# Second edge convolution of a graph network: source nodes in 3 blocks and 9 groups, all eight one-hots on ScalarE

**Profiler page.** The page is one execution under the profiler, slowest core; times in us unless marked ns, Lnnn a source line. Parts: engine busy times, 40 slices in busy tenths (PEclk is TensorE's granted clock), DMA queues, the critical chain, the costliest instruction groups (busy, mean ns, idle before and its releaser), DMA issues.

```text
span 3991.2 us, 107346 instructions
## 1 busy us (share of the span) xinstructions
PE 3446.4 (86%) x29290; PEld 2896.2 (73%) x29291; DVE 3308.7 (83%) x6453; ACT 2902.0 (73%) x3881; POOL 2781.9 (70%) x2702
## 2 busy tenths in 40 slices
PE   3459999999999699999999996888886888878887
PEld 3438888888888577777777776888885777757775
DVE  6789999999999788888888887888876887768876
ACT  2139999999999599999999994555533566646665
POOL 4347777777777477777777765787754777657774
PEclk9989999999999899999999997887777999989999
DMA  6011111111111321111111111111101222222221
GB/s 81 28 14 24 26 24 24 24 24 24 24 24 26 21 29 31 29 31 31 29 31 29 31 30 28 32 32 32 32 19 28 45 44 42 37 35 45 43 41 29
DMA packets 284088, 125.43 MB, mean 31 GB/s; under 512 B 178942, under 2 KB 258770, under 8 KB 284054
## 3 DMA queue, kind: packets, MB, share of 16 engines
q1 hardware_dynamic: 186838, 89.52, 9.7%
q0 software_dynamic: 83104, 29.07, 8.5%
q10 hardware_dynamic: 14112, 6.43, 0.7%
HBM read 123.01 MB, written 1.78 MB: 31 GB/s over the span
## 4 chain that ended last, share of the span: by engine, by line
PE 37%; POOL 23%; issue 21%; DVE 10%; DMA 4%; DVEq 4%; POOLq 0%; ACT 0%; SPq 0%; ACTq 0%
POOL gb L463 17%; PE ps L769 10%; PE ps L785 10%; PE ps L891 6%; POOL gb L453 6%; PE ps L840 2%; PE ps L775 2%; PE ps L683 2%; PE ps L907 2%; DMA eat<-vtab 2%; DMA gb<-table,idx 1%; DVE oht L1428 1%; DVE rest L1038 1%; DVE xt L1158 1%; PE ps L903 1%
## 5 line engine op out<-in xcount | busy, mean ns | idle before, releaser
L463 POOL DMA_INDIRECT gb<-table,idx x1568 | 1618.0, 1032 | 565.1 <-issue 451.3
L453 POOL DMA_INDIRECT gb<-table,idx x1029 | 1077.1, 1047 | 500.2 <-issue 441.7
L769 PE MATMUL ps<-big,oh 128*128 128x290 f32 (+1 forms) x7840 | 1264.9, 308 | 1.7 <-DVE big L1198 1.7
L769 PEld LDWEIGHTS ps<-big,oh 128*128 128x128 f32 x7840 | 1071.3, 191 | 124.6 <-DVE big L1198 2.2
L785 PE MATMUL ps<-w,ht 128*128 128x320 f32 x3136 | 1008.5, 444 | 119.0 <-DVE xt L1158 106.5
L563 ACT ACTIVATE oh<-iota_f,src_n 128x640 fp32r<-128x640 f32 x1372 | 1024.7, 815 | 0.0
L566 ACT ACTIVATE oh<-oh,ones 128x2560 fp32r<-128x2560 f32 (+1 forms) x392 | 849.4, 2167 | 12.8
L785 PEld LDWEIGHTS ps<-w,ht 128*128 128x128 f32 x3136 | 556.5, 191 | 380.5 <-DVE xt L1158 176.4
L1158 DVE TENSOR_TENSOR xt<-ps,gb 128x640 f32<-128x640 f32 x784 | 642.0, 819 | 77.6 <-PE ps L785 25.9
L649 ACT ACTIVATE rest<-rest,dst_f x1220 | 382.9, 389 | 317.7 <-PE ps L907 265.9
L1166 DVE TENSOR_REDUCE msg<-xt 128x80 f32<-128x1280 f32 (+1 forms) x392 | 580.2, 1480 | 0.0
(11 more groups left out here) (226 smaller groups left out, 2897.0 us busy)
## 6 DMA issues: line engine op xcount, KB each, us to landing
gb<-table,idx POOLq DMA_INDIRECT x2597, 2.4
eat<-in_eat SPq DMA_DIRECT2D x196, 192.0 KB, 2.4
eat<-vtab SPq DMA_DIRECT2D x98, 160.0 KB
eat<-vtab SPq DMA_DIRECT2D x49, 288.0 KB
eat<-vtab SPq DMA_DIRECT2D x98, 128.0 KB
rest<-in_edge_attr ACTq DMA_DIRECT2D x98, 64.0 KB, 1.9
idx<-in_src SPq DMA_DIRECT2D x245, 4.0 KB
idx<-in_dst SPq DMA_DIRECT2D x196, 4.0 KB, 1.5
```

Of the source, the lines that this page charges most:

```text
L453: nc.gpsimd.indirect_dma_start(out=(gb if p == 2 else gr)[:, b, t, 0:tabw[p]], out_offset=None, in_=tabs[p], in_offset=bass.IndirectOffset ...
L463: nc.gpsimd.indirect_dma_start(out=gb[:, b, t, 0:tabw[p]], out_offset=None, in_=tabs[p], in_offset=bass.IndirectOffsetOnAxis(ap=idx[:, b, ...
L769: mm = nc.tensor.matmul(out, oh5[:, b, t, c * P:(c + 1) * P], big[:, b, t, 0:W], start=False, stop=False, skip_group_check=True)
```

**Old kernel.**

| | before |
|---|---|
| median time | 4000.78 us |
| profiled execution, span | 3991.2 us |
| busy in the span: TensorE, VectorE, ScalarE, GpSimd | 3446.4, 3308.7, 2902.0, 2781.9 us |
| busy in the 100 us from 1900, second convolution: the same four | 95.21, 86.45, 96.59, 76.55 us |
| granted TensorE clock in those 100 us | 1.00 |

**Reference program.**

```python
w = _edge_weights(edge_attr, fc1_w1, fc1_b1, fc1_w2, fc1_b2)   # (E, 320), two small matmuls
wa = w[:, :NS * NS].reshape(E, NS, NS)                         # NS, NV = 16, 4
wb = w[:, NS * NS:].reshape(E, NV, NS)
s = s0[dst]                                                    # node rows of the first convolution
v = v0[dst]
path_a = jnp.einsum('ei,eij->ej', s, wa)
path_b = jnp.einsum('eic,ec,eij->ej', v, sh1, wb) * float(1.0 / np.sqrt(3.0))
msg = (path_a + path_b) * float(1.0 / np.sqrt(NS + NV))
node1 = _seg_mean(msg, src, N)                                 # sum over the edges of each src, over the count
```

**Modification.** In the second convolution (l = 1) a node number is split into 3 blocks of 128 (384 places) and 9 groups. A one-hot has 384 places instead of 640; `big` has 9 x 32 = 288 numbers for each edge instead of 160; a tile takes 3 scatter matmuls of 288 columns instead of 5 of 160, each block in a PSUM bank of its own (0, 1 and 4). ScalarE makes the one-hots of all eight tiles, and VectorE's one at line 1235 falls away. Group and negated place for the new split are worked out by VectorE between the two convolutions, in three operations, and kept in two new tensors. The read-out after the second convolution goes block by block. The first convolution is unchanged. The core of the diff:

```diff
+NCL = [NC, 3]
+NHL = [NH, 9]
-AT = 7
+AT = [7, T]
+SBANK = [[0, 1, 2, 3, 4], [0, 1, 4]]
+LD = [2, 1]
...
-                    t0, t1 = 4 * h, min(4 * h + 4, AT)
+                    t0, t1 = 4 * h, min(4 * h + 4, AT[l])
+                    cw = NCL[l] * P
                     for t in range(t0, t1):
-                        nc.scalar.activation(oh5[:, b, t, :], iota_f[:, 0:CW], ACT.Abs,
-                                             bias=src_n[:, bass.ds(s, 1), t]).then_inc(a_abs[l], 1)
+                        nc.scalar.activation(oh5[:, b, t, 0:cw], iota_f[:, 0:cw], ACT.Abs,
+                                             bias=src_nl[l][:, bass.ds(s, 1), t]).then_inc(a_abs[l], 1)
...
-                    for c in range(NC):
-                        out = ps[:, c, 0:W] if l == 0 else ps[:, c // 3, (c % 3) * W:(c % 3 + 1) * W]
-                        mm = nc.tensor.matmul(out, oh5[:, b, t, c * P:(c + 1) * P], big[:, b, t, 0:W],
+                    for c in range(NCL[l]):
+                        mm = nc.tensor.matmul(ps[:, SBANK[l][c], 0:W], oh5[:, b, t, c * P:(c + 1) * P], big[:, b, t, 0:W],
                                               start=False, stop=False, skip_group_check=True)
...
-                    V.tensor_tensor(big[:, b, 4 * h:4 * h + 4, 0:NH * MP[l]].rearrange("p t (h f) -> p t h f", h=NH),
-                                    repeat(parts[l][:, b, 4 * h:4 * h + 4, :].bitcast(F32), 2, NH),
-                                    bc(oh_h[:, b, 4 * h:4 * h + 4, :], MP[l]), ALU.mult).then_inc(o_done[l], 1)
+                    V.tensor_tensor(big[:, b, 4 * h:4 * h + 4, 0:NHL[l] * MP[l]].rearrange("p t (h f) -> p t h f", h=NHL[l]),
+                                    repeat(parts[l][:, b, 4 * h:4 * h + 4, :].bitcast(F32), 2, NHL[l]),
+                                    bc(oh_l[l][:, b, 4 * h:4 * h + 4, :], MP[l]), ALU.mult).then_inc(o_done[l], 1)
...
-                    if not first:
-                        dve.wait_ge(sc_mm[l], s * T)
-                    V.tensor_scalar(oh5[:, b, AT, :], iota_f[:, 0:CW], src_v[:, bass.ds(s, 1), AT], None,
-                                    ALU.is_equal).then_inc(l_done[l], 1)
+                    if AT[l] < T:
+                        if not first:
+                            dve.wait_ge(sc_mm[l], s * T)
+                        V.tensor_scalar(oh5[:, b, AT[l], :], iota_f[:, 0:CW], src_v[:, bass.ds(s, 1), AT[l]], None,
+                                        ALU.is_equal).then_inc(l_done[l], 1)
...
+                    link(V.tensor_scalar(src_h1[:, :, :], src_f[:, :, :], 1.0 / cw1, 0.5 / cw1 - 0.5, ALU.mult, ALU.add))
+                    link(V.tensor_scalar(src_h1[:, :, :], src_h1[:, :, :], ROUND, -ROUND, ALU.add, ALU.add))
+                    V.scalar_tensor_tensor(out=src_n1[:, :, :], in0=src_h1[:, :, :], scalar=float(cw1),
+                                           in1=src_f[:, :, :], op0=ALU.mult, op1=ALU.subtract).then_inc(s_thirds, 1)
```

More of the change, by code:

```diff
@@ L31 @@
 EPS = 1e-5
+ROUND = 1.5 * 2.0 ** 23
 DUMP = NP_ - 1
@@ L59 @@
 assert N > (NB - 1) * P
+assert NCL[1] * NHL[1] >= NB
 assert PAIRS % 2 == 1 and NSUP % 2 == 0 and NSUP % R == 2 and EP >= E and NP_ > N
@@ L108, in build @@
         src_n = sb("src_n", [P, NSUP, T])
+        src_h1 = sb("src_h1", [P, NSUP, T])
+        src_n1 = sb("src_n1", [P, NSUP, T])
+        src_hl = [src_h, src_h1]
+        src_nl = [src_n, src_n1]
         rhat = sb("rhat", [P, NSUP, T, 3])
@@ L139, in build @@
         oh_h = sb("oh_h", [P, 2, T, NH])
+        oh_g = sb("oh_g", [P, 2, T, NHL[1]])
+        oh_l = [oh_h, oh_g]
         oh_e = sb("oh_e", [P, 2, TE, NH])
@@ L225, in build @@
         s_row = sem("s_row")
+        s_thirds = sem("s_thirds")
         s_rowv = sem("s_rowv")
@@ L559, in source_onehots @@
                 def source_onehots(s, b, h):
-                    t0, t1 = 4 * h, min(4 * h + 4, AT)
+                    t0, t1 = 4 * h, min(4 * h + 4, AT[l])
+                    cw = NCL[l] * P
                     for t in range(t0, t1):
-                        nc.scalar.activation(oh5[:, b, t, :], iota_f[:, 0:CW], ACT.Abs,
-                                             bias=src_n[:, bass.ds(s, 1), t]).then_inc(a_abs[l], 1)
-                    act.wait_ge(a_abs[l], s * AT + t1)
-                    nc.scalar.activation(oh5[:, b, t0:t1, :], oh5[:, b, t0:t1, :].bitcast(F32),
+                        nc.scalar.activation(oh5[:, b, t, 0:cw], iota_f[:, 0:cw], ACT.Abs,
+                                             bias=src_nl[l][:, bass.ds(s, 1), t]).then_inc(a_abs[l], 1)
+                    act.wait_ge(a_abs[l], s * AT[l] + t1)
+                    nc.scalar.activation(oh5[:, b, t0:t1, 0:cw], oh5[:, b, t0:t1, 0:cw].bitcast(F32),
                                          ACT.Relu, bias=ones[:, 0:1], scale=-1.0).then_inc(a_done[l], 1)
@@ L584, in _ @@
                 hidden(0, 0)
+                if l == 1:
+                    act.wait_ge(s_thirds, 1)
                 for b in range(2):
@@ L750, in _ @@
             for l in range(2):
-                W = NH * MP[l]
+                W = NHL[l] * MP[l]
                 if l == 0:
                     pe.wait_ge(s_node, 1)
-                for bk in range(5 if l == 0 else 2):
+                for bk in SBANK[l]:
                     zero_bank(bk)
@@ L764, in scatter_tile @@
                         pe.wait_ge(a_done[l], s * 2 + (t // 4 + 1))
-                    if t == AT:
+                    if t == AT[l]:
                         pe.wait_ge(l_done[l], s * 2 + 2)
-                    for c in range(NC):
-                        out = ps[:, c, 0:W] if l == 0 else ps[:, c // 3, (c % 3) * W:(c % 3 + 1) * W]
-                        mm = nc.tensor.matmul(out, oh5[:, b, t, c * P:(c + 1) * P], big[:, b, t, 0:W],
+                    for c in range(NCL[l]):
+                        mm = nc.tensor.matmul(ps[:, SBANK[l][c], 0:W], oh5[:, b, t, c * P:(c + 1) * P], big[:, b, t, 0:W],
                                               start=False, stop=False, skip_group_check=True)
@@ L1192, in spread_half @@
                 def spread_half(s, b, h, early):
-                    dve.wait_ge(l_done[l], s * 2 + 1)
+                    dve.wait_ge(l_done[l], s * LD[l] + 1)
                     dve.wait_ge(m_lo[l], s * 2 + h + 1)
@@ L1230, in step @@
                         dve.wait_ge(o_done[l], s * 2 - 2)
-                    V.tensor_tensor(oh_h[:, b, :, :], bc(one_sup(src_h, s), NH), repeat(iota_f[:, 0:NH], 1, T),
+                    V.tensor_tensor(oh_l[l][:, b, :, :], bc(one_sup(src_hl[l], s), NHL[l]), repeat(iota_f[:, 0:NHL[l]], 1, T),
                                     ALU.is_equal).then_inc(l_done[l], 1)
-                    if not first:
-                        dve.wait_ge(sc_mm[l], s * T)
-                    V.tensor_scalar(oh5[:, b, AT, :], iota_f[:, 0:CW], src_v[:, bass.ds(s, 1), AT], None,
-                                    ALU.is_equal).then_inc(l_done[l], 1)
+                    if AT[l] < T:
[3 more added lines that the diff above has]
+                                        ALU.is_equal).then_inc(l_done[l], 1)
                     reduce_half(s, b, 0, first)
@@ L1289, in _ @@
                     dve.sem_inc(s_node, 1)
+                    cw1 = NCL[1] * P
+                    link(V.tensor_scalar(src_h1[:, :, :], src_f[:, :, :], 1.0 / cw1, 0.5 / cw1 - 0.5, ALU.mult, ALU.add))
+                    link(V.tensor_scalar(src_h1[:, :, :], src_h1[:, :, :], ROUND, -ROUND, ALU.add, ALU.add))
+                    V.scalar_tensor_tensor(out=src_n1[:, :, :], in0=src_h1[:, :, :], scalar=float(cw1),
+                                           in1=src_f[:, :, :], op0=ALU.mult, op1=ALU.subtract).then_inc(s_thirds, 1)
                     link(V.tensor_scalar(rcs[:, :], rcs[:, :], float(MJ) ** -0.5, None, ALU.mult))
@@ L1300, in _ @@
                 else:
[L1301 to L1306, removed]
+                    for c in range(NCL[1]):
+                        n = len(range(c, NB, NCL[1]))
+                        sums = t1[:, bass.ds(c, n, NCL[1]), 0:D]
+                        av = ps[:, SBANK[1][c], 0:n * MP[1]].rearrange("p (h f) -> p h f", f=MP[1])
+                        link(V.tensor_copy(sums, av[:, :, 0:D]))
+                        link(V.tensor_tensor(sums, sums, av[:, :, D:2 * D], ALU.add))
                     link(V.tensor_tensor(t1[:, :, 0:D], t1[:, :, 0:D], bc(rcs[:, :], D), ALU.mult))
```

**Estimate beforehand.** GpSimd's gather calls were taken to set the second convolution's pace; longer holds add 64 us, or 53 by the first convolution's mean gather, while setup and tail nearly cancel. Forecast 4058 us, between 4030 and 4080.

**Effect.** Change in run time: +1.8%.

The changed kernel takes 4069.09 us (median of 5 runs, 4060.76 to 4076.61) beside 4000.93 us for the kernel before (5 runs, 3992.43 to 4012.01). The ratio is 1.0175, with a 95% interval of 1.016 to 1.019: slower by 68 us, clear of the noise though under 2%.

A forecast was written before the change was run, and what follows sets the result against it.

The forecast's parts named there:

- the savings on ScalarE and TensorE: Second convolution: shorter one-hots (five blocks to three) and 24 scatter matmuls instead of 40 are off the path, however much they save.
- VectorE's longer step: Second convolution: VectorE is off the path, but a spread of about 1.35 us instead of 0.815 holds gathers up.
- The hold of a gather: Second convolution: a gather starting inside a spread is held about the overlap less 0.12 us; 1.05 us per supertile, not 0.40.
- 53 us from the mean gather of the first convolution: Lower estimate for the second convolution: 8 x (1.063 - 0.995) = 0.54 us per supertile, 53 us more.
- The sum by instructions: Second convolution: holds of 0.38 and 0.67 us, a supertile of 11.0 us, 98 x 0.65 = 64 us more.
- The way to the other side: Second convolution: spreads settle just behind gather starts, none is held, 98 x 0.40 us go: 3962 us; faster had chance 0.10.

**Why the prediction was right, and where it was off.**

The main cause: GpSimd's gathers, eight for each of 98 supertiles with only 0.30 us of issue between them, set the pace of the second convolution, and a gather that starts while VectorE runs the spread (the multiplication that fills `big`) is held by it, for the overlap less 0.12 us. The change made the spread 1.35 us long instead of 0.82, and the mean gather went from 995 to 1078 ns, where one that is not held takes 945: holds of 1.06 us in a supertile instead of 0.40. Over 98 supertiles that is 65 us, and the second convolution became 65.5 us longer. The runs that show it as the cause: the kernel before with the wide spread and the wider one-hot of its groups, nothing else touched, took 4099.6 us beside 3989.4 on the same chip (ratio 1.0277, 1.025 to 1.0305); the change with the spread cut to its old width, which leaves four of nine groups out, took 3954.69 us (ratio 0.9914, 0.9887 to 0.9941).

Point by point:

- That the savings on ScalarE and TensorE are worth nothing was right. ScalarE went from 96.6 to 71 us busy in 100, and spent the rest waiting for TensorE.
- That VectorE's longer step matters only by what it holds was right, as far as its waiting has room. A reduction of 0.74 us added behind the spreads of the kernel before left it at 3992.65 us beside 3989.4 (ratio 1.0011, 0.9995 to 1.0026), and VectorE's wait for its gathers shrank by 0.65 us in each step.
- The hold of a gather, overlap less 0.12 us, was right. The forecast for the changed kernel was one of 0.38 and one of 0.67 us in a supertile of 11.0 us; one supertile of the trace shows 0.46 and 0.65 in 11.09, and the mean over 500 us is holds of 1.06 in 11.06.
- The size is the step that was off, by a little. Two sums stood side by side: 64 us from the holds, instruction by instruction, and 53 us from the mean gather of the first convolution, whose spread is as long. The predicted time, 57 us above the kernel before, lay between them. Measured were 68 us by the medians; in the two profiles the second convolution alone is 65.5 us longer. The sum by instructions was the right one. In the first convolution the gathers start at other places beside the spreads, and those that a spread holds take mostly 1.09, 1.41 or 1.56 us, here 1.31 to 1.62: so its mean gather isn't a price for this stage.
- The way to the other side, spreads that settle just behind gather starts so that none is held, didn't come about after the change, but exists: with the change and the narrow spread nearly every start falls where no spread holds it, the mean gather was 945 ns, and the kernel came to 35 us below the kernel before. The forecast for that state was 39.
- What had not been forecast: TensorE's granted clock in the second convolution fell from 1.00 to between 0.92 and 0.97. It is not what cost the time: the wide spread alone cost 110 us at a clock of 1.00, and after the change no gather came later than its 0.30 us of issue.

A rule that fits this stands in the Trainium skill, page "SBUF — State Buffer", section "Who interferes with whom": VectorE and GpSimd share one pair of ports into SBUF, and "A DVE instruction with two SBUF inputs contends with a GpSimd instruction that reads SBUF". The traces agree as far as the spread goes: with two inputs in SBUF it held each gather that started more than some 0.12 us before its end, by up to 0.90 us. That the gather is held at reading its row numbers, which lie in SBUF, was not tried. The same section of the Trainium skill says that a reduction never contends on trn2, and the run with the added reduction agrees, with gathers of 0.94 to 0.95 us beside it. The other way round the spreads were not held: in 500 us of the changed kernel all 91 start 0.4 to 0.7 us into a gather, and each takes 1.35 us.

**What to carry to other kernels.**

When GpSimd's gathers run back to back, price VectorE's instructions not by their length but by which gather starts fall inside them: lay the starts of the one over the other in the timeline, and count each overlap. First find out which instructions hold at all: here the spreads did, and a one-hot of 640 numbers (0.22 us at an overlap of 0.34), while reductions of 1.48 us and products of 0.82 us with one input in PSUM did not. A longer instruction can lengthen the stage although the engine that runs it, and the engines it relieves, have time to spare. If the long instruction is needed, try it in pieces: here four pieces for one turned a ratio of 1.0175 to the kernel before into one of 0.9933, although VectorE had more to do and was then busy 97.39 of 100 us.

**What the runs showed that was not expected.**

A gather is held only by the instruction under way at its start. Pieces of 0.45 us that follow each other with no gap hold one for 0.14 us, where the whole of 1.35 us held one for 0.65. It also goes the other way: with the spread in pieces, one of the two casts of 64 numbers that VectorE makes in a supertile takes 0.32 us instead of 0.18. It starts 0.64 us into a gather and ends with it (timeline of that kernel):

```profile
1910.49 0.95 POOL L476 DMA_INDIRECT gb<-table,idx  x1 [0.30 <-issue]
...
1911.13 0.32 DVE L1199 CAST parts<-msg 128x64 fp32r<-128x64 f32 x1
```

The gather ends at 1911.44 and the cast at 1911.45. A cast that starts earlier in a gather isn't held: in the changed kernel one starts at 1910.35, 0.38 us into a gather, and takes 0.18 us.

TensorE's granted clock was 0.92 to 0.97 in the 100 us stretches after the change, and 1.00 in those with the narrow spread, where the same matmuls are done in supertiles of 10.00 instead of 11.06 us. The lower means come from short falls: from 1735 to 1738 us the clock is 0.50, and from 1738 it is 1.00 again; shortly before, at 1733.47, a wait of 2.13 us of TensorE for VectorE's products had ended. Ahead of the weights' matmuls it idles 76.4 us in 500 after the change and 70.2 with the narrow spread, but in single waits of up to 2.3 us in the one and 1.5 in the other; with the wide spread alone and with the spread in pieces, both at 1.00, the longest are 1.4 and 1.0 us. Other waits as long, one of 2.14 us that ended at 1722.44, were followed by no fall. So the longer waits go with the lower clock; that they bring it about was not tried, and stays open.
